# Adding x on TensorE in the result bank, with ScalarE copying the sum to x and VectorE taking statistics from the bank

**Profiler page.** The page is one execution under the profiler, slowest core; times in us unless marked ns, Lnnn a source line. Parts: engine busy times, 40 slices in busy tenths (PEclk is TensorE's granted clock), DMA queues, the critical chain, the costliest instruction groups (busy, mean ns, idle before and its releaser), DMA issues. The chain is left out here.

```text
span 2037.5 us, 26657 instructions
## 1 busy us (share of the span) xinstructions
PE 1635.1 (80%) x9056; PEld 1292.2 (63%) x9056; DVE 1265.3 (62%) x2658; ACT 864.7 (42%) x1493; POOL 620.4 (30%) x410
## 2 busy tenths in 40 slices
PE   5989898965899779999999635543599999999870
PEld 2435343424778668888888424433599899999870
DVE  4767676775766557777777489995243343333455
ACT  1674757562333244444444225432354443544320
POOL 4002020001444424433344464445111110111236
PEclk8979898986898989999999867665799999999985
DMA  8400000000111344444443421102221222212225
GB/s 295 185 1 1 1 0 0 1 0 32 40 44 42 135 155 154 154 143 138 141 144 124 147 80 42 42 33 72 82 80 46 86 84 76 71 57 77 84 69 165
DMA packets 116799, 169.31 MB, mean 83 GB/s; under 512 B 9960, under 2 KB 84584, under 8 KB 116592
## 3 DMA queue, kind: packets, MB, share of 16 engines
q1 hardware_dynamic: 104432, 134.75, 20.2%
q0 software_dynamic: 12288, 33.57, 5.1%
HBM read 106.10 MB, written 62.18 MB: 83 GB/s over the span
## 5 line engine op out<-in xcount | busy, mean ns | idle before, releaser
L2093 PE MATMUL ex_gp<-ex_hT,w_part 128*128 128x432 f32 x1152 | 248.3, 371 | 26.6 <-DVE ex_aT L2208 24.8
L2093 PEld LDWEIGHTS ex_gp<-ex_hT,w_part 128*128 128x128 f32 x1152 | 221.5, 195 | 42.0 <-DVE ex_aT L2208 30.7
L2124 PE MATMUL ex_yp<-ex_aT,w_part 128*128 128x432 f32 x1152 | 231.5, 360 | 0.0
L2153 ACT ACTIVATE ex_gp<-ex_gp 128x432 f32<-128x432 f32 x192 | 99.7, 519 | 292.5 <-PE ex_gp L2093 292.5
L2124 PEld LDWEIGHTS ex_yp<-ex_aT,w_part 128*128 128x128 f32 x1152 | 214.9, 188 | 8.7
L2208 DVE TENSOR_TENSOR ex_aT<-ex_gp,ex_aT 128x432 fp32r<-128x432 f32 x192 | 114.0, 606 | 130.4 <-ACT ex_aT L2157 130.4
L2060 POOL TENSOR_TENSOR w_part<-staging_all,w_part 128x2048 fp32r<-128x2048 f32 x14 | 63.8, 4580 | 375.0 <-ACT w_part L2149 375.0
L1955 DVE TENSOR_TENSOR ex_aT<-ex_a,ex_aT 128x512 fp32r<-128x512 f32 x92 | 160.0, 1739 | 2.3
L1893 PE MATMUL ex_dd<-ex_w_part,ex_aT 128*128 128x256 f32 x1104 | 143.3, 287 | 1.6
L1882 PE MATMUL ex_gp<-ex_hT,ex_w_part 128*128 128x512 f32 x552 | 142.3, 394 | 2.1 <-DVE ex_hT L1944 2.1
L1882 PE MATMUL ex_up<-ex_hT,ex_w_part 128*128 128x512 f32 x552 | 141.5, 392 | 0.0
(11 more groups left out here) (360 smaller groups left out, 3280.3 us busy)
## 6 DMA issues: line engine op xcount, KB each, us to landing
slots<-zero SPq DMA_DIRECT2D x70, 256.0 KB, 7.1
staging_all<-L_ffn_w SPq DMA_DIRECT2D x16, 1024.0 KB, 9.7
ex_rows<-slots SPq DMA_DIRECT2D x23, 512.0 KB, 4.0
y<-ex_ysb SPq DMA_DIRECT2D x23, 512.0 KB, 3.0
ex_rows<-slots SPq DMA_DIRECT2D x24, 432.0 KB
y<-ex_ysb SPq DMA_DIRECT2D x24, 432.0 KB
staging_all<-L_ffn_gate_w SPq DMA_DIRECT2D x12, 512.0 KB, 4.8
staging_all<-L_ffn_up_w SPq DMA_DIRECT2D x12, 512.0 KB, 5.9
```

The costliest lines, as they stand in the source:

```text
L2093: mm = pe.matmul(gp[f % NA][:, 0:BLK], w_part[s // NB1 % 2][:, pw, c:c + P], hT[:, ph, k, :], start=k == 0 and q == 0, stop=k == KD - 1 an ...
L2124: mm = pe.matmul(yp[j][:, 0:BLK], w[:, pw, c:c + P], aT[:, pa, k, :], start=k == 0 and q == 0, stop=k == FK - 1 and q == 2)
L2153: act.activation(gp[f % NA][:, 0:BLK], gp[f % NA][:, 0:BLK], ACT.Silu).then_inc(a_ready, 1)
```

**Timings so far.**

- time before, median of 3 (lowest to highest): 2043.03 us (2041.37 to 2044.77)
- profiled execution: its time, its span: 2039.52 us, 2037.5 us
- mean granted TensorE clock of the profiled execution, share of full speed: 0.878
- busy over the span: PE, DVE, ACT, POOL: 80%, 62%, 42%, 30%
- the same from 1222 to 1273 us, one period of `middle` (51 us): PE, DVE, ACT, POOL busy: 28.45, 47.33, 28.20, 23.87 us
- granted clock from 1222 to 1273 us: 0.70

**Task.**

```
x = x + gb * _L0_ffn_ref(h, ...)
...
h = _layernorm(x, axis=-1) * (1 + ca) + sa
x = x + ga * _L1_attn_ref(h, phazor_real, phazor_imag, ...)   # recurrence along the tokens
h = _layernorm(x, axis=-1) * (1 + cb) + sb
x = x + gb * _L1_ffn_ref(h, router_w, w1, w2)
...
# inside _L1_ffn_ref, whose input x is that h:
return combined.reshape(B, T, H) + x
```

**Change tried.** TensorE no longer transposes alone. For each 128 by 128 block it first multiplies the identity by the block of x into the bank, and then adds the block to be turned back by a matmul against the identity, so the bank holds the new x. ScalarE copies the bank to x (`onto`, in the ScalarE program), and VectorE's adds go. The statistics of the routing norm are read from the bank instead of x, and ScalarE copies a bank of the recurrence after its two statistics are taken.

```
+            def onto_x(i, T, t, columns):
+                for k, col in enumerate(columns):
+                    to = bk[i % 3][:, t * D + k * P:t * D + (k + 1) * P]
+                    pe.matmul(to, ident[:, :], x[:, T, k * P:(k + 1) * P], start=True, stop=False)
+                    mm = pe.matmul(to, col, ident[:, :], start=False, stop=True)
+                return mm
...
             def turn_back(gg, u, kinds=("h", "gated")):
...
+                        if kind == "gated":
+                            mm = onto_x(i, gg * TPG + 2 * u + t, t, [src[:, gg % 2, k, c:c + P] for k in range(KD)])
+                            continue
...
             def turn_y(b):
...
                     for t in range(2):
-                        for k in range(KD):
-                            c = (2 * u + t) * P
-                            mm = pe.transpose(bk[i % 3][:, t * D + k * P:t * D + (k + 1) * P], r[:, k, 0, c:c + P], ident[:, :])
+                        c = (2 * u + t) * P
+                        mm = onto_x(i, b * TPB + 2 * u + t, t, [r[:, k, 0, c:c + P] for k in range(KD)])
                     mm.then_inc(bk_ready, 1)
...
             def norm_router(b, g):
+                act.wait_ge(x_rec, (b + 1) * UB)
                 act.wait_ge(norm_L, b + 1)
...
+            def onto(b, u, kind, done):
+                T = b * TPB + 2 * u
+                i = fill_of[kind, b * UB + u]
+                act.wait_ge(bk_ready, i + 1)
+                act.activation(x[:, T:T + 2, :], bk[i % 3][:, :].rearrange("p (t d) -> p t d", d=D), ACT.Copy
+                               ).then_inc(done, 1)
+
+            def keep_recurrence(b):
+                for u in range(UB):
+                    act.wait_ge(l_stats, b * TPB + 2 * u + 2)
+                    onto(b, u, "rec", x_rec)
...
                     exponentials(p - 2)
                     for u in range(UB):
                         keep(p - 2, u)
+                    for u in range(UB):
+                        onto(p - 2, u, "gated", x2_done)
                     continue
...
                     keep(p - 2, 0)
+                    onto(p - 2, 0, "gated", x2_done)
                     copy_lT(p - 2, 1)
                     keep(p - 2, 1)
+                    onto(p - 2, 1, "gated", x2_done)
...
                     if L:
                         keep(p - 2, 2 + u)
+                        onto(p - 2, 2 + u, "gated", x2_done)
                 if L:
                     exponentials(p - 2)
+                if R:
+                    keep_recurrence(p - 1)
...
-            def add_recurrence(b):
-                for u in range(UB):
-                    i = fill_of["rec", b * UB + u]
-                    dve.wait_ge(bk_ready, i + 1)
-                    xx = x[:, b * TPB + 2 * u:b * TPB + 2 * u + 2, :]
-                    dve.tensor_tensor(xx, xx, bk[i % 3][:, :].rearrange("p (t d) -> p t d", d=D), ALU.add).then_inc(x_rec, 1)
...
             def router_stats(b):
                 for t in range(TPB):
-                    dve.wait_ge(x_rec, b * UB + t // 2 + 1)
-                    dve.bn_stats(env["stats"][:, b * TPB + t], x[:, b * TPB + t]).then_inc(l_stats, 1)
+                    i = fill_of["rec", b * UB + t // 2]
+                    dve.wait_ge(bk_ready, i + 1)
+                    dve.bn_stats(env["stats"][:, b * TPB + t], bk[i % 3][:, t % 2 * D:(t % 2 + 1) * D]).then_inc(l_stats, 1)
...
-            def add_gated(b, u):
-                i = fill_of["gated", b * UB + u]
-                dve.wait_ge(bk_ready, i + 1)
-                xx = x[:, b * TPB + 2 * u:b * TPB + 2 * u + 2, :]
-                dve.tensor_tensor(xx, xx, bk[i % 3][:, :].rearrange("p (t d) -> p t d", d=D), ALU.add).then_inc(x2_done, 1)
...
-                    if L:
-                        add_gated(p - 2, u)
                     if C:
                         combine(p, u)
...
                 if R:
-                    add_recurrence(p - 1)
                     router_stats(p - 1)
                     norm_columns(p - 1, norm_L)
...
             take_logits(BATCH - 1)
             route(BATCH - 1)
-            for u in range(UB):
-                add_gated(BATCH - 1, u)
```

**Outcome.** New time over old: 1.0031, so close to no change.

The changed kernel takes 2047.30 us (median of 12; 2044.45 to 2050.41) against 2041.21 us (2034.52 to 2046.33) for the kernel before, timed beside it: a ratio of 1.0031, 95% interval 1.0023 to 1.0040. It is about 6 us slower. The traced execution took 2044.81 us, so it is one of its shorter ones.

The account below looks back on a forecast made before the run. VectorE was taken to pace the middle stage and GpSimd's sends of batches 2 and 3 to set the tail. ScalarE's order, +5.5 to 6 us, minus 1 us of gains gave +5 us: 2048 us, range 2041 to 2054.

Parts of the forecast that it names:

- the sum behind it: Whole kernel: +5.5 to 6 us from ScalarE's order less 1 us of gains, so +5 us, 2048 us.
- The forecast of 2048 us, slower: Whole kernel: 2048 us, range 2041 to 2054; chance slower 0.55, within 0.2% 0.31, faster 0.14.
- The delay: ScalarE after period 1: normalization for the next scan stands behind four copies, 4.9 us later, 6.4 at half clock.
- The case of half the clock: After period 1: if TensorE refills at half the clock, ScalarE's normalization comes 6.4 us later instead of 4.9.
- The gains of the later periods: Middle stage: -0.5 us in each of periods 2 and 3, nothing in period 4.
- the copies of the later batches do not delay their scans: ScalarE, later periods: the normalization lies behind a wait for the ranks, with room for the copies.
- The strongest case named for a faster kernel: Early-freed gated banks keep TensorE's clock higher; periods 2 to 4 give back 3 us each, 2039 us; faster overall 0.14.
- The banks of statistics did wait for the refill: Fourth recurrence bank waits for first statistics, copy and refill, 0.8 + 0.7 + 1.9 us; 4.2 us with its statistics.
- the gated fills did delay the sums: Middle stage: gated banks on TensorE, about 1.9 us each instead of 0.5, delay VectorE's sums; delay itself given no size.

Follow-up runs that it names:

- the gated part alone: The changed kernel with the recurrence put back to VectorE, only the gated adds on TensorE with ScalarE copies: 2039.38 us against 2039.89 before, ratio 0.9994.
- the recurrence alone: The changed kernel with the gated adds put back to VectorE, only the recurrence added on TensorE: 2049.65 us against 2039.89 before, ratio 1.0048.

**Why the predicted time was right, and the sum behind it was not.**

**The forecast of 2048 us, slower, held:** 2047.3 us was measured, ratio 1.0031 (1.0023 to 1.0040). The forecast was 5 us more than before, and 6.1 were measured.

**The main cause that the runs show.** The recurrence of batch 0 makes the next scan wait (VectorE's scan, one a batch). Its input is normalized by ScalarE, which now first copies four banks to x, each after its statistics and the last after a refill of a bank. The second scan starts 45.3 us after the first instead of 41.5. With batch 0's recurrence alone put back to VectorE the kernel took 2040.0 us against 2041.2 for the kernel before (ratio 0.9995, 0.9984 to 1.0006), the scan came after 41.4 us, and the middle stage (from the first scan to the first send of batch 2) was 201.5 us long instead of 205.3. The order alone, as one added wait in the kernel before, cost 3 us (1.0015, 1.0002 to 1.0029). So the loss goes when batch 0's part of the change goes, and the wait with it. The wait itself is 3.8 us of stage time, and faster later periods give most of it back; how the whole kernel comes to lose 6 us is shown only in part (below).

**The delay was over-sized.** The prediction put 4.9 us between the columns and the start of the normalization, or 6.4 us if TensorE refills at half the clock, entered 5.5 to 6 in its sum, and assumed that all of it reaches the scan. The start was indeed 4.91 us behind the columns, 4.7 us more than before, but the scan only 3.8. The two normalizations and their transposed copies took 8.2 us instead of 9.1, because TensorE's transposes had stood behind the fourth bank of the recurrence, which is now filled before the normalization: in the kernel before the first transposes started 1.53 us after it, and in the changed one 0.73 us. The case of half the clock was seen too, in the changed kernel cut after the middle stage: VectorE's wait for that bank was 2.98 instead of 1.45 us, the normalization started 6.43 us after the columns, as forecast, and the scan was 5.6 us late.

**The gains of the later periods were under-sized.** Forecast were 0.5 us in each of periods 2 and 3 (from the second scan to the third, and to the fourth) and nothing in period 4 (from there to the first send of batch 2); the first trace shows 1.0, 1.15 and 0.7. That the copies of the later batches do not delay their scans was right: the third and fourth scans wait 0.22 and 0.21 us (0.21 before). The strongest case named for a faster kernel, gated banks freed early and 3 us given back in each of these periods, came in part: 2.9 us in all three. The banks of statistics did wait for the refill, as forecast (1.45 us), and the gated fills did delay the sums (0.8, 1.2 and 1.8 us in period 2).

**So the sum of the stage was wrong.** It was to be +5 us and is +0.6 to +2.0 in four traces (+3.8 - 1.0 - 1.15 - 0.7 = +0.9 in the first). The gross gain is eaten by TensorE: with plain transposes in place of the two matmuls, the copies and their order kept and x left out (so that the second mixture gets other values), the stage is 195.1 us, 10.2 shorter than the change's, and the kernel takes 2034.9 us, 0.24% less than before (0.9976, 0.9962 to 0.9990).

**What stays open.** The whole kernel is 6 us slower, the stage about 1. Against the change, putting batch 0's recurrence back took 7.3 us off the whole by the medians and 3.8 off the stage. In the traces of the change the second mixture, whose code is unchanged, takes 605.2 to 609.2 us against 604.0, and most of the largest difference is TensorE's clock (last section). The traced executions of the change (2040.0 to 2044.8 us) were shorter than its median, so they may miss a part. The same kernels cut after the stage, without the second mixture, still differ by 4 us in the mean, with five executions each.

One pattern runs through the variants. The two kernels in which VectorE makes all additions, the one before and the one with the added wait, took 604.0 and 600.6 us for the second mixture; all seven traces in which ScalarE copies banks to x, with both parts changed, either part alone, batch 0's recurrence put back or x left out, took 605.2 to 613.2. The change of the whole kernel (medians) minus that of the stage (traces) says the same: 0.1 us for the added wait, but 5.2 for the change, 3.5 for the gated part alone, 2.7 for the recurrence alone, 1.7 with batch 0's recurrence put back and 4.2 without x on TensorE. So some 2 to 5 us seem to come with the new work, but outside the stage. Two traces on one side are few, chance is not excluded, and no run shows a cause.

The step of the prediction that failed is the sum: it reached the right time with a stage 4 us too slow and nothing behind it, so that the hit is in good part luck.

**What to carry to other kernels.**

When work moves from the engine that paces a stage to an idler one, look up what stands next in the idle engine's program: here copies at the end of a period held up the input of the next scan, and the wait in one period (3.8 us) cost more than the other periods gained (2.9 us). Price the new work on the receiving engine too, since an add folded into TensorE's fill made a bank last 1.8 us instead of 0.5 and put waits where VectorE's adds had been. And when a stage's stretch in the trace and the whole time disagree, take the stretch from several traces before either is believed.

**What the hardware showed that was not expected.**

TensorE's granted clock can fall in the middle of a busy stage. At the first change of an expert's weights in the second mixture, two short waits of TensorE (0.83 and 1.2 us) are the same in both traces; the clock stayed at full speed in one and went to the lower of its two levels (1.2 instead of 2.4 GHz) in the other. Matmuls and granted clock there, before and then after (timeline; then stretches with the busy time and instructions of PE, PEld, DVE, ACT and POOL, clock, DMA share and GB/s):

```profile
1479.91 1.47 PE L2093 MATMUL ex_gp<-ex_hT,w_part 128*128 128x432 f32 x6 [0.83 <-DVE ex_aT L2208]
1482.58 2.62 PE L2093 MATMUL ex_gp<-ex_hT,w_part 128*128 128x432 f32 x12 [1.20 <-DVE ex_aT L2208]
...
1482.00:1486.00 4.00, 3.42 (x21) 3.27 (x22) 2.35 (x4) 3.34 (x8) 4.00 (x2) 1.00 0.02 6
```

```profile
1481.72 1.45 PE L2093 MATMUL ex_gp<-ex_hT,w_part 128*128 128x432 f32 x6 [0.83 <-DVE ex_aT L2208]
1484.39 4.13 PE L2093 MATMUL ex_gp<-ex_hT,w_part 128*128 128x432 f32 x12 [1.21 <-DVE ex_aT L2208]
...
1482.00:1486.00 4.00, 2.79 (x11) 2.27 (x11) 1.75 (x3) 3.43 (x7) 4.00 (x2) 0.78 0.05 17
1486.00:1490.00 4.00, 4.00 (x22) 3.75 (x21) 1.14 (x3) 2.40 (x6) 3.33 (x1) 0.79 0.00 0
```

The 12 matmuls took 4.13 instead of 2.62 us, and the block around them 24.54 instead of 23.04 us. The second mixture has seven weight changes. Blocks of 24.4 us or more, in which the granted clock fell, number one in the trace of before and none in that of the kernel with the added wait; four, three and two in the three traces of the change; four with the gated part alone, two with the recurrence alone, four with batch 0's recurrence put back, and five without x on TensorE. At 1.5 us each that is 3 us between executions of one kernel, and 7.5 us between the extremes, in the same code: as much as the whole effect of the change. The Trainium skill, "TensorE: Matmul & The Clock Gate", Part 1 on the HAM clock gate, says that the activity monitor runs freely and does not start anew with the kernel, so that the same kernel meets it in another phase each time. The three traces of the change agree: their code is the same and they lose the clock at different weight changes (first, third, fifth and seventh; second, fourth and seventh; first and seventh). Why the two kernels that add on VectorE lost it once in 14 changes, and the seven other traces 24 times in 49, no run shows.
